# Five PSUM banks in place of three for the up products of a feed-forward, and its rounds written out

## The diff under test

The up products go round five banks, in the order 4, 5, 6, 2, 3, and five of them are issued ahead of the first down pair. On all five engines the four bodies of `finish` are written out, with no loop.

```diff
-FF_BANKS = 3
+FF_BANKS = (4, 5, 6, 2, 3)
...
-            turns(sp, B // 2, finish)
+            written_out(B // 2, finish)
...
-            turns(pool, B // 2, finish)
+            written_out(B // 2, finish)
...
-                        nc.scalar.activation(hT[:, f, :], ps[:, 4 + f % FF_BANKS, :], ACT.Gelu_apprx_tanh, bias=b1_col[:, f:f + 1]).then_inc(gelu_done, 1)
+                        nc.scalar.activation(hT[:, f, :], ps[:, FF_BANKS[f % len(FF_BANKS)], :], ACT.Gelu_apprx_tanh, bias=b1_col[:, f:f + 1]).then_inc(gelu_done, 1)
...
-            turns(act, B // 2, finish)
+            written_out(B // 2, finish)
...
-            turns(dve, B // 2, finish)
+            written_out(B // 2, finish)
...
-                    ins = nc.tensor.matmul(ps[:, 4 + f % FF_BANKS, :], v1[:, f * P:(f + 1) * P], pT[:, :], start=(n == 0), stop=(n == 1))
+                    ins = nc.tensor.matmul(ps[:, FF_BANKS[f % len(FF_BANKS)], :], v1[:, f * P:(f + 1) * P], pT[:, :], start=(n == 0), stop=(n == 1))
...
-                    for f in range(FF_BANKS):
+                    for f in range(len(FF_BANKS)):
                         up(b, f)
                     for f in range(0, FJ, 2):
                         ins = down_pair(b, f)
-                        for ahead in range(f + FF_BANKS, min(f + FF_BANKS + 2, FJ)):
+                        for ahead in range(f + len(FF_BANKS), min(f + len(FF_BANKS) + 2, FJ)):
                             up(b, ahead)
...
-            turns(pe, B // 2, finish)
+            written_out(B // 2, finish)
```

## The program it belongs to

```python
x = x + tanh(g_xattn) * attention(layernorm(x), ctx, ctx, mask, relative_bias, Wq, bq, Wk, bk, Wv, bv, Wo, bo)
# the feed-forward, with D = 256, RANK = 64, FF = 1024
n = layernorm(x)
P = n @ U1                  # [8, 512, 64]
H = gelu(P @ V1 + b1)       # [8, 512, 1024]
Q = H @ U2                  # [8, 512, 64]
x = x + tanh(g_ffn) * (Q @ V2 + b2)
```

## Baseline

| | before |
|---|---|
| median of 3 runs | 779.61 us (779.47 to 779.71) |
| the profiled execution | 777.79 us |
| its span | 776.0 us |
| TensorE busy | 709.0 us, 91% |
| VectorE busy | 564.6 us, 73% |
| ScalarE busy | 546.8 us, 70% |
| GpSimd busy | 405.7 us, 52% |

### Its profile

How to read it: one execution, slowest core, us unless ns; L and a number is a source line. 1 busy time by engine, 2 the same in 40 slices (tenths; PEclk the granted TensorE clock), 3 DMA queues, 4 the chain that set the end, 5 groups by cost and what they waited for, 6 DMA issues and landing times.

```text
span 776.0 us, 13863 instructions
## 1 busy us (share of the span) xinstructions
PE 709.0 (91%) x4750; PEld 459.6 (59%) x4750; DVE 564.6 (73%) x1427; ACT 546.8 (70%) x722; POOL 405.7 (52%) x380
## 2 busy tenths in 40 slices
PE   6799867899999999999999999999999558988996
PEld 6688755466566655666556665666656345555552
DVE  4999968587787778778778777877877275666541
ACT  2477667688888888888888888888888134545433
POOL 2556555465566656656556655655655153434410
PEclk9999989999999999999999999999999789999999
DMA  6566574561551551642642633524610312222201
GB/s 196 171 228 205 189 199 144 120 144 42 115 141 31 130 131 27 143 112 43 148 104 47 150 89 62 147 69 86 146 44 10 116 56 86 82 81 81 81 27 54
DMA packets 54607, 83.00 MB, mean 107 GB/s; under 512 B 8625, under 2 KB 38865, under 8 KB 51666
## 3 DMA queue, kind: packets, MB, share of 16 engines
q1 hardware_dynamic: 46866, 74.89, 37.0%
q10 hardware_dynamic: 7680, 7.34, 3.0%
HBM read 61.22 MB, written 20.97 MB: 106 GB/s over the span
## 4 chain that ended last, share of the span: by engine, by line
PE 75%; DVE 9%; ACT 5%; DMA 5%; issue 3%; POOL 2%; SPq 1%; ACTq 0%; DVEq 0%; POOLq 0%
PE ps L1023 28%; PE ps L978 16%; PE ps L1036 15%; PE ps L930 6%; PE ps L1098 4%; ACT hT L678 3%; PE ps L1091 3%; DMA k_st<-qk_parts_dram 2%; DVE zf L727 2%; PE ps L1133 2%; DVE x_in L709 2%; PE ps L1081 1%; DVE stats L698 1%; DMA qk_parts_dram<-parts 1%; DMA c_in<-in_ctx_dram 1%
## 5 line engine op out<-in xcount | busy, mean ns | idle before, releaser
L776 DVE CUSTOM_DVE_ANT_0 t_sb<-ps,bias_sb 128x512 f32<-128x512 f32 x512 | 335.1, 685 | 109.7 <-PE ps L978 109.2
L463 POOL TENSOR_TENSOR t_sb<-mx,t_sb 128x512 f32<-128x512 f32 x256 | 261.0, 1041 | 180.1 <-DVE mx L776 180.1
L625 ACT ACTIVATE p_sb<-ps 128x1024 f32<-128x1024 f32 x256 | 258.8, 1011 | 24.7 <-PE ps L1023 24.7
L1023 PE MATMUL ps<-ident,t_sb 128*128 128x128 f32 x2048 | 267.0, 273 | 0.5 <-ACT t_sb L594 0.3
L1023 PEld LDWEIGHTS ps<-ident,t_sb 128*128 128x128 f32 x2048 | 237.6, 141 | 22.0 <-issue 2.7
L594 ACT ACTIVATE t_sb<-t_sb,mx 128x512 f32<-128x512 f32 x256 | 180.0, 715 | 58.3 <-DVE mx L776 58.3
L978 PE MATMUL ps<-k_st,q_st 97*128 97x512 bf16 x512 | 176.5, 385 | 11.5 <-DMA k_st<-qk_parts_dram 7.8
L1036 PE MATMUL ps<-p_sb,v_win 128*32 128x512 f32 x1024 | 136.3, 607 | 0.6 <-ACT p_sb L625 0.6
L978 PEld LDWEIGHTS ps<-k_st,q_st 97*128 97x128 bf16 x512 | 49.5, 98 | 124.1 <-DVE mx L776 112.1
L678 ACT ACTIVATE hT<-ps,b_col 128x512 f32<-128x512 f32 x64 | 40.5, 684 | 39.7 <-PE ps L1091 39.7
L422 POOL TENSOR_TENSOR rstd<-mv,eps_pow 128x4 f32<-128x4 f32 x16 | 8.7, 545 | 96.7 <-DVE mv L703 96.7
(11 more groups left out here) (97 smaller groups left out, 814.4 us busy)
## 6 DMA issues: line engine op xcount, KB each, us to landing
bias_sb<-xattn_relative_bias_dram SPq DMA_DIRECT2D x16, 1024.0 KB, 6.3
qk_parts_dram<-parts SPq DMA_DIRECT2D x16, 768.0 KB, 4.3
q_st<-qk_parts_dram SPq DMA_DIRECT2D x15, 384.0 KB, 7.7
k_st<-qk_parts_dram SPq DMA_DIRECT2D x15, 384.0 KB, 9.8
x_in<-in_x_dram ACTq DMA_DIRECT2D x8, 512.0 KB, 5.3
values_dram<-o_sb SPq DMA_DIRECT2D x128, 32.0 KB, 1.7
n_in<-values_dram SPq DMA_DIRECT2D x8, 512.0 KB, 4.1
x<-in_x_dram SPq DMA_DIRECT2D x8, 512.0 KB, 5.0
```

The costliest lines, as they stand in the source:

```text
L463: ins = nc.gpsimd.tensor_tensor(t_sb[:, s % 2, t, :], mx[:, s % 2, t:t + 1].broadcast_to([P, S]), t_sb[:, s % 2, t, :], ALU.subtract)
L625: nc.scalar.activation(p_sb[:, s % (2 * GROUP), 2 * p:2 * p + 2, :], ps[:, 2 + 2 * p:4 + 2 * p, :], ACT.Exp, scale=-1.0).then_inc(exp_done, 1)
L776: nc.vector.tensor_tensor_reduce(out=t_sb[:, s % 2, t, :], in0=ps[:, t % 2, :], in1=bias_sb[:, u, t, :], scale=1.0, scalar=LOWEST, op0=ALU ...
L1023: ins = nc.tensor.transpose(ps[:, 2 + k, t * P:(t + 1) * P], t_sb[:, w, t, k * P:(k + 1) * P], ident[:, :])
```

## Expected

The prediction took a TensorE-ScalarE chain to bound the last sixth of the span, then TensorE's own work, with VectorE next. Gains of 6 x 2.2 + 2 x 2.45 = 18.1 us gave 761.5 us, range 758.5 to 766.

## On the chip

The edit saved 2.5% of the run time.

| | before | after |
|---|---|---|
| median | 779.66 us (779.47 to 782.05, 4 runs) | 760.08 us (759.85 to 762.26, 4 runs) |
| the profiled execution | 777.79 us | 762.26 us |
| its span | 776.0 us | 760.5 us |
| TensorE busy | 709.0 us, 91% | 703.7 us, 93% |
| VectorE busy | 564.6 us, 73% | 564.8 us, 74% |

The ratio of after to before is 0.9748, with a 95% interval of 0.9722 to 0.9774: 19.6 us less, about 2.5%. The two profiled executions are 15.5 us apart, as the one of before is at the fast end of its kernel's runs and that of after the slowest of its own. So the gain is read inside the last stage, not off the spans.

The account below looks back on a forecast made before the run.

Parts of the forecast that it names:

- The main cause: Last stage: down pair 1.08 us, up 0.67, gelu 0.70 form one chain; TensorE idles four times a batch with three banks.
- TensorE's own work as the new floor: Last stage, five banks: sixteen ups 3.74 us plus four down pairs 4.32 make 8.06 us, 2.5 us less a batch.
- VectorE as what bounds next: First six feed-forward batches: normalised tokens end at 716.0, so the turning begins at 716.05 and 2.2 us are won each.
- The sum: Eight feed-forward batches: six win 2.2 us each, the seventh and eighth 2.45 us each, 18.1 us in all.
- Writing the rounds out: Last stage: brings little by itself, as rounds at a loop's turn are as long as those within it.
- The rival of late code and a lower clock: Straight code fetched late every batch and TensorE losing clock cost more than the 18 us won: 783 us; chance of slower 0.03.

## Looking back

### Why the prediction was right

The forecast was 761.5 us, in a range of 758.5 to 766; the kernel took 760.08 us against 779.66. The direction and the mechanism held. The last stage won 17.9 us where the sum gave 18.1, with two of its terms a little off; the medians differ by 19.6 us, and no step of the forecast accounts for the rest.

- **The main cause.** Before, each of the last three pairs of down products of a batch waited for a gelu whose up product TensorE had issued only after the down pair before it, and the first pair waited for the second gelu with nothing else issued meanwhile. That made a ring of down pair 1.08 us, up 0.67 us and gelu 0.70 us, about 2.5 us a turn with the gaps. With five banks the ups are issued far enough ahead, and TensorE's idle time before the down products fell from 14.7 to 0.0 us over the stage. No step of the round but TensorE's order of issue had to move for this: with all five banks and the rounds written out, but only three ups issued ahead as before, the kernel took 778.82 us, 0.9999 of before.
- **TensorE's own work as the new floor.** The forecast gave the sixteen up matmuls and the four down pairs 8.06 us, from spacings of 0.234 us and 1.08 us. With the kernel after it was 8.35 us to the turning (the transpose of the next batch's normalised tokens), as VectorE came later. Where VectorE was taken off the chain, by moving an addition of GpSimd, the stretch from the first up to the turning is 8.03 us (668.76 to 676.79).
- **VectorE as what bounds next.** The forecast held that in the first six of the eight batches the turning would wait for the normalised tokens, and that 2.2 of 2.5 us would be won. For the five steady batches, the second to the sixth, that is so: rounds went from 17.53 to 15.35 us (15.66 in the third), and TensorE waits 0.19 us for those tokens. In the first batch it is not so. When GpSimd's addition was moved from beside the normalising to behind it, the step fell from 3.37 to 1.38 us, the round to 15.12 us and the stage from 120.7 to 119.2 us. The Trainium skill, SBUF — State Buffer, section "Who interferes with whom", says that VectorE in a two-port mode and GpSimd hold a shared pair of SBUF ports in turn, and that the one that comes second is blocked for the whole instruction, not slowed. The trace agrees on the blocking: the first of four like operations took 2.39 us and the others 0.40 us, beside an addition of 2.37 us that had begun 0.13 us earlier.
- **The sum.** The forecast was 6 x 2.2 + 2 x 2.45 = 18.1 us. From the starts of the residuals, and for the last two batches of the eighth batch's first up (759.03 and 745.91), in the two traces the first batch went from 17.86 to 15.44 us (2.42), the next five from 87.67 to 77.05 (10.62, or 2.12 each), the seventh from 16.07 to 13.63 (2.44), and the eighth from 16.97 to 14.59 (2.38): 17.9 us. The five steady batches gave 0.4 us less than 5 x 2.2, of which 0.3 us is a short stop of VectorE in the third. The first batch was mis-sized by 0.2 us, the other way: there the residual starts at once with the first up, not 0.2 us behind it, so the tokens were ready at 647.9 us, before TensorE's last down product at 648.1, and VectorE did not bound it.
- **Writing the rounds out.** The forecast said that it brings little. Alone it gave 779.48 us, a ratio of 1.0011 (0.9999 to 1.0024), and the banks without it gave 761.38 us, 0.9777 (0.9756 to 0.9798) of before, with steady rounds of 15.35 us as with it.
- **The rival of late code and a lower clock.** It did not come to pass: the granted clock stayed at 1.00, the level of 2.4 GHz, in the rounds after as before, and the one stop seen that a late fetch of code could explain, which was not tried, cost 0.3 us.
- **What stays open.** The medians differ by 19.6 us and the stage by 17.9. The other 1.7 us lie ahead of the stage or in the scatter between runs: 4 runs against 4 have an interval of 17.6 to 21.7 us, which holds 17.9, and 19 runs of the kernel before on one chip lay between 776.83 and 780.32 us. In the two profiled executions the stretch ahead of the stage goes the other way: the stage starts 2.4 us later in the kernel after (639.79 against 637.43). Part of that is the clock: the eight transposes just ahead of the stage took 1.94 us at a granted clock of 0.50, the level of 1.2 GHz, and 1.33 us at 0.75 in the kernel before. In the 10.6 us ahead of them TensorE had been busy for 3.8 us in the kernel after and for 4.1 us in the kernel before; why the clock differed stays open. No mechanism ahead of the stage was found that the change would touch.
- **Whether it takes five banks** is not shown. In the second batch of the kernel after the first two gelus end at 656.38 and 656.96 us, and the fourth and fifth up start at 656.43 and 656.89. So three banks in the same order, with a wait for the gelu ahead of each reuse, would by an estimate from these starts cost about 0.1 us a batch. It was not run.

### What to carry to other kernels

Where a small ring of matmul, activation and matmul stands in the chain of waits, count how many producers TensorE has issued before the first consumer: here it was enough that one pair of consumers stands between a producer and its reader. Free PSUM banks matter only as far as the order of issue uses them, and banks of a tile that is dead at that point of the round can serve: two of the five here are such. Before taking them, work out from the rows when the reader of each bank is done, as fewer may do. Work out the next limit from the rows before, as it cuts the gain: here it was an elementwise step at 3.37 us that takes 1.38 us once GpSimd is not at work beside it.

### What the runs showed that was not expected

All four kernels with the rounds written out have a short stop of VectorE in the third batch, between two of the small operations of the layer norm. The chain of waits of the kernel after has it:

```profile
673.45 0.18 DVE mv L703
673.63 0.20 issue
673.84 0.33 DVE mv L703 x3
```

From residual to normalising it takes 5.04 us there and 4.73 in the neighbouring batches; with the loop kept the same stretch takes 4.75 us. Where VectorE bounds the round the batch is 0.3 us longer (15.67 against 15.35); where it has slack, as in the kernel with only the rounds written out, or with GpSimd's addition moved, no round is. That it is the fetch of new code was not tried.

With the loop ScalarE loads its table three times in the stage, once in each turn of the loop, 1.28 us each, and written out once, always in idle time, so that it gave nothing back. The Trainium skill, ScalarE activation tables: per-element evaluation and per-set limits, section "Table sets in the compiler and the runtime", says that the compiler places table loads per block; the traces agree, with a load in every turn of the loop's body, three in all, against one.

The last store of attention ahead of the stage differs from trace to trace: 1.67 us in the kernel before, and 2.85 us in the one with only the rounds written out, while in the kernel after the store took 1.67 us and an issue on the queue's engine ahead of it 1.49 us in place of 0.42. Either makes spans differ by more than 1 us between kernels whose code is the same up to there, and is a reason to read a change in its own stage.
